# Replanned instruction orders, quarter-size weight broadcasts, four powers by logarithm and exponential, and idle matmuls at the start of a two-layer metaformer kernel

## Chip, cores and metric

The kernel runs on 8 cores of one Trainium2 chip. Each core works alone on two of the 16 images; there is no exchange between cores. The metric is the device time of the slowest core in microseconds (us). A smaller number is better.

## What is computed

The input is x, (16 images, 64 channels, 56 x 56 pixels), in float32. The reference, cut to its core:

```python
x = x + L0_conv(_ln_c(x))            # per-image mean -> small circuit -> sigmoid gate per channel
t = tokens(x)                        # one token per pixel, 64 channels
t = t + L0_ffn(_ln_t(t))             # softmax gate over 8 experts, top 2 kept; each expert is
                                     # gelu(t @ W1[e] + b1[e]) @ W2[e] + b2[e], hidden size 128
x = x + L1_conv(_ln_c(image(t)))     # four binarized 1x5 and 5x1 convolutions, dilation 1 and 2
t = tokens(x)
t = t + L1_ffn(_ln_t(t))             # the 1567 highest routed tokens of an image get
                                     # w * (gelu_tanh(t @ w1 + b1) @ w2 + b2); hidden size 256
```

Every layer starts with a normalization over the 64 channels of a pixel, so that 1 / sqrt(variance + eps) is needed for each pixel four times. All eight experts are evaluated for every token, and the ones outside the top 2 get weight 0.

## The kernel before

A core holds 128 rows: 2 images x 64 channels. The 3136 pixels of an image are cut into 7 chunks of 448 pixels, and a chunk into 4 tiles of 112. All stages of all chunks are named by a tuple, as ("up", chunk, expert), and a table written out by hand, TIMETABLE, gives each of them a number. The list ORDER is the stages sorted by that number, and each engine walks through ORDER and executes its own share of it. The numbers so set only the order of the work on each engine (and on the SP queue, which issues the DMAs); what is waited for are semaphores. Engines are in order: an instruction that waits holds up all that stands behind it on its engine.

The stages of a chunk k in layer L (1 to 4):

- **Normalization.** "tc": TensorE (PE) transposes and centres four tiles into a PSUM bank (L772). "sq": ScalarE (ACT) squares them (L683). "vsum": VectorE (DVE) sums them over the channels (L959). "rstd": GpSimd (POOL) raises the sums to the power -0.5 (L642). "mulT": DVE scales (L968). "back": PE transposes back (L781). "evac" (L692 with the sum over pixels in layer 1, L694 elsewhere) or "split" and "low" (layer 3) copy out of PSUM.
- **Circuit** (after layer 1): "circ_sum" (L985 to L987), two pairs of tiny matmuls, "circ_pow" on POOL (L646), and "x1", DVE's update of the seven chunks (L1002).
- **Experts.** "glog" are the gate's logits (L805); three gate groups of chunks 0, 1 to 2 and 3 to 6 run the top-2 selection on DVE (L1027 to L1050); "cw_rows" transposes a chunk's weights (PE, L814) and "cw_read" copies them out (ACT, L713). "store" writes them to DRAM (L607) and "cast" reads them back, each row for 64 partitions at once (L616): that is the weight broadcast, tile weight_bcast, in a ring of two chunks. For each expert then "up" (PE, L824), "gelu" (ACT, L728), "down" (PE, L833), "mulw" (DVE, L1061, output times broadcast weight) and "acc" (POOL, L651). "up" writes the banks up0 and up1 in turn (program names Z0, Z1, each two banks wide), "down" the banks O0 and O1.
- **Convolution**: "conv" (PE, L850, fp16 in two parts), "conv_read" (DVE, L1066). "prep_conv" (L946 to L950) makes the signs of the taps.
- **Last layer**: "fup", "fgelu", "fdown", "ffn" (L824, L728, L892, L734), "rlog" the routing logits (L860), "resid" (POOL, L657).
- **Selection**: the threshold of the top 1567 is found by ten digits of a radix search between DVE and PE (L1093 to L1107), then the mask, and per chunk "mask_wide" (ACT, L743), "out_spread" (PE, L901), "out_mul" (DVE, L1137), "out_add" (DVE L1143, POOL L662) and "out".
- **"idle"**: matmuls of zeros (L786) whose output nobody reads.

VS and RS, the sums of squares and their powers, are rings of four chunks. The function sets of ACT are loaded where a function needs another one, or ahead of that by a one-element activation at L672.

Of the kernel before, what the change touches and what calls it, by code (L numbers as in the profile page):

```python
# [14 lines left out]
P = 128  # L15
# [51 lines left out]
def const_tables():  # L67
# [18 lines left out]
    for m in range(16):  # L86
# [26 lines left out]
    },  # L113
    "back": {
# [30 lines left out]
    "conv": {
        (0,): 132.04, (1,): 139.88, (2,): 173.08, (3,): 162.48, (4,): 177.24, (5,): 191.89, (6,): 194.26,
    },
    "conv_read": {
        (0,): 133.73, (1,): 141.57, (2,): 174.77, (3,): 164.17, (4,): 178.93, (5,): 193.58, (6,): 195.95,
    },  # L150
    "cw_read": {
        (0,): 39.99, (1,): 60.05, (2,): 63.06, (3,): 86.63, (4,): 88.11, (5,): 90.12, (6,): 94.9,
    },
    "cw_rows": {
        (0,): 38.96, (1,): 58.81, (2,): 62.31, (3,): 85.92, (4,): 87.4, (5,): 88.88, (6,): 91.46,
    },
# [17 lines left out]
    },  # L174
    "evac": {
# [3 lines left out]
    },  # L179
    "fdown": {  # L180
        (0,): 184.07, (1,): 190.05, (2,): 200.17, (3,): 214.94, (4,): 209.83, (5,): 219.79, (6,): 223.84,
    },
    "ffn": {
        (0,): 186.06, (1,): 192.04, (2,): 202.16, (3,): 216.93, (4,): 211.82, (5,): 221.78, (6,): 225.83,
    },
    "fgelu": {
        (0, 0): 182.31, (0, 1): 180.68, (1, 0): 184.22, (1, 1): 187.58, (2, 0): 198.57, (2, 1): 189.83, (3, 0): 200.32,
        (3, 1): 206.7, (4, 0): 208.28, (4, 1): 205.61, (5, 0): 218.65, (5, 1): 217.56, (6, 0): 219.78, (6, 1): 222.7,
    },
    "fup": {  # L190
        (0, 0): 181.13, (0, 1): 179.61, (1, 0): 183.15, (1, 1): 186.51, (2, 0): 197.5, (2, 1): 188.03, (3, 0): 199.25,
        (3, 1): 205.46, (4, 0): 207.21, (4, 1): 204.54, (5, 0): 213.42, (5, 1): 212.5, (6, 0): 218.71, (6, 1): 221.63,
    },
    "gate": {
        (0,): 38.09, (1,): 57.58, (2,): 84.77,
    },
    "gate_both": {
        (0,): 37.11, (1,): 55.2, (2,): 81.84,
    },
    "gate_exp": {  # L200
        (0,): 35.11, (1,): 52.19, (2,): 78.7,
    },
    "gate_first": {
        (0,): 35.1, (1,): 52.76, (2,): 77.89,
    },
    "gate_max": {
        (0,): 34.69, (1,): 51.64, (2,): 77.08,
    },
    "gate_second": {
        (0,): 35.89, (1,): 53.82, (2,): 80.06,  # L210
    },
    "gate_sum": {
        (0,): 37.71, (1,): 56.58, (2,): 83.62,
    },
    "gelu": {
# [31 lines left out]
        (): 249.18,  # L247
    },
    "mask_count": {
        (): 247.82,  # L250
    },
    "mask_hits": {
        (): 246.87,
# [952 lines left out]
```

## Time and profile before

| | us |
|---|---|
| median of 3 runs | 275.25 |
| lowest and highest | 274.76, 275.33 |
| the profiled execution | 274.69 |
| its span, slowest core (core 5) | 272.3 |
| its span, fastest core (core 7) | 265.1 |
| PE busy in the span | 243.3 (89%) |
| DVE, ACT, POOL busy | 143.5, 126.9, 126.2 |

The profile is of one execution, and all its times are microseconds from the first instruction of the core. "Span" is from the first to the last instruction; the profiled execution lasted 2.4 us longer than it. The column PEclk (or "clock") is the TensorE clock that was granted, 1.00 for 2.4 GHz and 0.50 for 1.2 GHz. PEld is the loading of weights, which lies beside the matmuls. "Idle before" is the time for which the engine did nothing ahead of a group, with what ended it. A busy PE is not always useful: idle matmuls count as busy.

### The profile page before, as it was taken

The numbers are of one execution on the slowest core, as the hardware profiler recorded it, in microseconds if no ns is written. First come the engines' busy times: TensorE is split into PE (matmuls) and PEld (weight loads), VectorE is DVE, ScalarE is ACT, GpSimd is POOL, SyncE is SP. The second block draws the span as 40 slices with busy tenths as digits, with TensorE's granted clock in tenths as the row PEclk, the third lists the DMA queues.
The fourth block names the chain that finished last, engine by engine and source line by source line (L and its number), as shares of the span: only waits on it lengthen the run. The fifth ranks groups of instructions, "written<-read, shape, count | busy, mean of one in ns | idle before, by whom it ended". The sixth has DMA issues, their size and how long they took to land.

```text
span 272.3 us, 4009 instructions; the slowest of 8 cores (265.1 to 272.3 us)
## 1 busy us (share of the span) xinstructions
PE 243.3 (89%) x1365; PEld 118.2 (43%) x1365; DVE 143.5 (53%) x331; ACT 126.9 (47%) x176; POOL 126.2 (46%) x100
## 2 busy tenths in 40 slices
PE   3866799789998869999999999999999998968883
PEld 3843466344453224223234434343645654434452
DVE  1684553169444982533447665567334222766755
ACT  2551046535554926556553666526572664400041
POOL 5880322254727364665658636786742543000013
PEclk9987558968999988999999999999999999965555
DMA  6900000930099306844355600000000000000006
GB/s 159 289 9 4 0 0 4 206 68 0 16 239 222 74 5 167 207 117 116 86 135 135 137 2 0 2 1 2 0 0 2 0 2 0 2 0 0 0 2 235
DMA packets 10450, 18.00 MB, mean 66 GB/s; under 512 B 848, under 2 KB 10176, under 8 KB 10432
## 3 DMA queue, kind: packets, MB, share of 16 engines
q1 hardware_dynamic: 10288, 17.63, 26.6%
q8 instruction: 11, 0.18, 0.3%
q10 hardware_dynamic: 144, 0.13, 0.1%
q14 instruction: 7, 0.06, 0.1%
HBM read 15.95 MB, written 1.81 MB: 65 GB/s over the span
## 4 chain that ended last, share of the span: by engine, by line
PE 63%; DVE 13%; issue 9%; POOL 7%; DMA 5%; ACT 1%; SPq 0%; DVEq 0%; POOLq 0%
PE up L824 19%; PE bank_O L833 16%; PE bank_T L772 8%; POOL rstd L642 6%; PE bank_O L850 4%; PE bank_O L892 4%; PE bank_N L781 3%; DMA weight_bcast<-cw_scratch 3%; PE bank_N L876 2%; PE bank_N L805 2%; DVE select_hits L1096 2%; DVE select_count L1098 2%; DVE weighted L1061 1%; DMA const_early<-early 1%; PE bank_N L860 1%
## 5 line engine op out<-in xcount | busy, mean ns | idle before, releaser
L651 POOL TENSOR_TENSOR x<-x,weighted 128x448 f32<-128x448 f32 x56 | 63.7, 1138 | 46.4 <-DVE weighted L1061 45.1
L728 ACT ACTIVATE gelu<-up,w_first 128x896 f32<-128x896 f32 x56 | 56.2, 1005 | 44.1 <-PE up L824 26.0
L642 POOL TENSOR_TENSOR rstd<-var_sum,minus_half 112x8 f32<-112x8 f32 x28 | 46.7, 1674 | 41.2 <-DVE var_sum L959 41.1
L824 PE MATMUL up<-norm,w_first 64*128 64x448 f32 x224 | 59.4, 610 | 0.7 <-ACT gelu L728 0.7
L833 PE MATMUL bank_O<-gelu,w_more 128*64 128x448 f32 x224 | 56.4, 582 | 3.0 <-DVE weighted L1061 3.0
L1061 DVE SCALAR_TENSOR_TENSOR weighted<-bank_O,w_first,weight_bcast 128x448 f32<-128x448 f32 x56 | 38.1, 682 | 36.8 <-PE bank_O L833 29.6
L959 DVE TENSOR_REDUCE var_sum<-square 112x8 f32<-112x520 f32 x28 | 19.4, 692 | 36.3 <-ACT square L683 34.2
L824 PEld LDWEIGHTS up<-norm,w_first 64*128 64x128 f32 x224 | 17.7, 191 | 28.7 <-issue 27.2
L772 PEld LDWEIGHTS bank_T<-const_early,x 128*112 128x112 f32 x168 | 22.4, 198 | 13.2 <-issue 9.2
L772 PE MATMUL bank_T<-const_early,x 128*112 128x128 f32 x168 | 26.5, 307 | 1.1 <-DVE x L1002 1.1
L683 ACT ACTIVATE square<-bank_T 112x512 f32<-112x512 f32 x23 | 13.7, 597 | 26.6 <-PE bank_T L772 26.6
L833 PEld LDWEIGHTS bank_O<-gelu,w_more 128*64 128x64 f32 x224 | 11.4, 137 | 32.3 <-issue 31.3
L968 DVE SCALAR_TENSOR_TENSOR norm_tok<-bank_T,rstd 112x512 f32<-112x512 f32 x23 | 15.8, 687 | 12.9 <-POOL rstd L642 9.4
L662 POOL TENSOR_TENSOR x<-x,x_in 128x448 f32<-128x448 f32 x3 | 4.0, 1343 | 35.3 <-DVE x_in L1137 35.3
L781 PE MATMUL bank_N<-const_early,norm_tok 112*128 112x112 f32 x100 | 16.0, 287 | 4.0 <-DVE norm_tok L968 3.9
L781 PEld LDWEIGHTS bank_N<-const_early,norm_tok 112*128 112x128 f32 x100 | 11.1, 151 | 16.4 <-DVE norm_tok L968 9.7
L728 ACT ACTIVATE gelu<-up,w_more 128x896 f32<-128x896 f32 x14 | 13.9, 1006 | 7.5 <-issue 4.7
L743 ACT ACTIVATE mask_wide<-route_mask 112x512 f32<-112x512 f32 x7 | 4.3, 627 | 25.2 <-DVE route_mask L1132 23.6
L657 POOL TENSOR_TENSOR x<-x,norm 128x448 f32<-128x448 f32 x7 | 7.9, 1132 | 14.2 <-ACT norm L694 13.5
L824 PE MATMUL up<-norm,w_more 64*128 64x448 f32 x56 | 13.8, 581 | 0.0
L694 ACT ACTIVATE norm<-bank_N 128x448 f32<-128x448 f32 x14 | 7.6, 540 | 13.1 <-PE bank_N L781 13.1
L977 DVE TENSOR_TENSOR stack<-bank_N,stack 64x448 f16<-64x448 f32 x14 | 8.7, 622 | 6.8 <-ACT stack L700 6.7
(136 smaller groups left out, 256.9 us busy)
## 6 DMA issues: line engine op xcount, KB each, us to landing
weight_bcast<-cw_scratch SPq DMA_DIRECT2D x28, 448.0 KB, 6.7
x_in<-x SPq DMA_DIRECT2D x7, 224.0 KB, 6.3
out<-x SPq DMA_DIRECT2D x7, 224.0 KB, 2.0
w_more<-more SPq DMA_DIRECT2D x1, 611.5 KB, 9.7
w_first<-weights SPq DMA_DIRECT2D x1, 596.0 KB, 8.6
cw_scratch<-cw_rows SPq DMA_DIRECT2D x7, 28.0 KB, 6.2
const_late<-late SPq DMA_DIRECT2D x1, 132.0 KB, 7.2
const_early<-early ACTq DMA_DIRECT2D x1, 128.0 KB, 3.7
```

The source lines that it names most:

```text
L642: pool.tensor_tensor(RS[:, n % VS_RING, :], VS[:, n % VS_RING, :], HALF_NEG[0:TL, :], ALU.pow).then_inc(s_rs, 1)
L651: pool.tensor_tensor(chunk(X2, k), chunk(X2 if e else X1, k), TMP[:, slot(TMP_RING, "mulw", k, e), :], ALU.add).then_inc(s_acc, 1)
L683: act.activation(SQ[:, n % SQ_RING, :, 1:C + 1], flat("tc", layer, k)[0:TL, :].rearrange("p (g c) -> p g c", c=C), ACT.Square).then_inc(s_ ...
L728: act.activation(G[:, n % G_RING, :, :], Z[BANK[stage]][:, :, 0:T], func, bias=bias[:, e:e + 1]).then_inc(s_free[BANK[stage]], 1)
L772: last = pe.matmul(flat(*stage)[0:TL, j * P:(j + 1) * P], tile({1: X0, 2: X1, 3: X2, 4: X3}[layer], k, j), col["center"], start=True, stop ...
L781: last = pe.transpose(flat(*stage)[:, j * TL:(j + 1) * TL], NTK[:, slot(NT_RING, "mulT", layer, k), j * P:(j + 1) * P], ident[0:TL, 0:TL])
L824: last = pe.matmul(Z[BANK[stage]][:, i, 0:T], w[h, e, :], src[h, k * T:(k + 1) * T], start=True, stop=True)
L833: last = pe.matmul(flat(*stage)[C * i:C * i + C, 0:T], W2E[:, e, :], G[:, HIDDEN["gelu", k, e] % G_RING, i, :], start=True, stop=True)
L850: last = pe.matmul(flat(*stage)[g:g + 2 * CO, 0:T], CWS[:, hv, n, :], S3[:, i, r0:r0 + ROWS, c0:c0 + W], start=n == 0, stop=n == len(OFFSE ...
L959: dve.tensor_reduce(VS[:, n % VS_RING, :], SQ[:, slot(SQ_RING, "sq", layer, k), :, with_eps], AX.X, ALU.add).then_inc(s_vs, 1)
L968: dve.scalar_tensor_tensor(NTK[:, n % NT_RING, :].rearrange("p (g c) -> p g c", c=C), flat("tc", layer, k)[0:TL, :].rearrange("p (g c) -> ...
L1061: dve.scalar_tensor_tensor(TMP[:, n % TMP_RING, :], flat("down", k, e)[:, 0:T], col["b2c"][:, e:e + 1], BCW[:, q % BCW_RING, e, :], ALU.ad ...
```

## The change

1. All numbers of TIMETABLE are new, and with them the order on every engine. Stages "guess" and "newton" come in for (layer, chunk) = (1, 1), (1, 3), (1, 5) and (2, 0), and "rstd" goes for these four. "prep_conv" comes after the last layer-1 "mulT". cw_rows(0) comes after down(0, 0) instead of before it. glog(2) comes before down(0, 2). On PE cw_rows(3) comes after up(2, 3), up(2, 4), up(2, 5) and down(2, 1) instead of before them. tc(3, 0) moves from behind down(1, 7) to before up(1, 5). The last stage takes the chunks in the order 3, 2, 6, 0, 5, 4, 1 instead of 1, 0, 2, 5, 4, 3, 6. There are 54 idle matmuls in the table instead of 51.
2. A "cast" covers two experts instead of four: 56 DMAs of 224 KB instead of 28 of 448 KB, each pair with its own semaphore.
3. Four powers go by ACT and DVE: y = exp(-0.5 ln v), then y (1.5 - 0.5 v y y).
4. Eight idle matmuls run on PE ahead of everything else.
5. VS and RS hold all layers and chunks, so their ring waits go. Layer 1's transpositions use six buffers (the second halves of Z0 and Z1 are added), and the first "up" on each of Z0 and Z1 waits for the reads of that half.
6. The multiplication by 1/PIX ahead of the circuit goes (the circuit's ratio does not depend on it).

```diff
-SQ_RING, VS_RING, NT_RING, G_RING, TMP_RING = 2, 4, 3, 4, 3
+SQ_RING, NT_RING, G_RING, TMP_RING = 2, 3, 4, 3
+IDLE_FIRST = 8
 TIMETABLE = {
...
+    "guess": {
+        (1, 1): 8.33, (1, 3): 10.45, (1, 5): 13.65, (2, 0): 26.47,
+    },
+    "newton": {
+        (1, 1): 9.08, (1, 3): 13.24, (1, 5): 14.35, (2, 0): 27.53,
+    },
...
-EARLY_T, EARLY_N, OUT_BANKS = ("T", "Z0", "Z1", "O0"), ("N", "O1"), ("T", "N", "Z0", "Z1")
+EARLY_T, EARLY_N, OUT_BANKS = ("T", "Z0", "Z1", "O0", "Z0b", "Z1b"), ("N", "O1"), ("T", "N", "Z0", "Z1")
...
-        VS = sb("var_sum", [TL, VS_RING, TOK])
-        RS = sb("rstd", [TL, VS_RING, TOK])
+        VS = sb("var_sum", [TL, len(EPS), CHUNKS, TOK])
+        RS = sb("rstd", [TL, len(EPS), CHUNKS, TOK])
+        LN = sb("log_var", [TL, CHUNKS, TOK])
+        NW = sb("newton", [TL, TOK])
...
-                    k, h = piece
-                    n = place("cw_read", k)
+                    k, q = piece
+                    n, two = place("cw_read", k), slice(2 * q, 2 * q + 2)
                     sp.wait_ge(s_rowout[n % 2], 16 * (n // 2 + 1))
                     if n >= BCW_RING:
-                        done(sp, "down", *before(BCW_RING, "cw_read", k), 4 * h + 3)
+                        done(sp, "down", *before(BCW_RING, "cw_read", k), 2 * q + 1)
                     for i in range(2):
-                        rows = rows_out[k].rearrange("(e i) t -> i e t", i=2)[i, 4 * h:4 * h + 4, :]
-                        sp.dma_start(BCW[HALF[i], n % BCW_RING, 4 * h:4 * h + 4, :],
-                                     rows.unsqueeze(0).to_broadcast([C, 4, T])).then_inc(s_cast[n % 2][h], 16)
+                        rows = rows_out[k].rearrange("(e i) t -> i e t", i=2)[i, two, :]
+                        sp.dma_start(BCW[HALF[i], n % BCW_RING, two, :],
+                                     rows.unsqueeze(0).to_broadcast([C, 2, T])).then_inc(s_cast[n % 2][q], 16)
...
-                    n = place("vsum", layer, k)
-                    pool.wait_ge(s_vs, n + 1)
-                    if n >= VS_RING:
-                        done(pool, "tc", *before(VS_RING, "vsum", layer, k))
-                    pool.tensor_tensor(RS[:, n % VS_RING, :], VS[:, n % VS_RING, :], HALF_NEG[0:TL, :], ALU.pow).then_inc(s_rs, 1)
+                    pool.wait_ge(s_vs, place("vsum", layer, k) + 1)
+                    pool.tensor_tensor(RS[:, layer - 1, k, :], VS[:, layer - 1, k, :], HALF_NEG[0:TL, :], ALU.pow).then_inc(s_rs, 1)
...
-            table(ACT.Exp)
+            table(ACT.Ln)
...
+                elif name == "guess":
+                    layer, k = piece
+                    act.wait_ge(s_vs, place("vsum", layer, k) + 1)
+                    act.activation(LN[:, k, :], VS[:, layer - 1, k, :], ACT.Ln).then_inc(s_log, 1)
+                    act.wait_ge(s_log, place("guess", layer, k) + 1)
+                    act.activation(RS[:, layer - 1, k, :], LN[:, k, :], ACT.Exp, scale=-0.5).then_inc(s_guess, 1)
...
+            for _ in range(IDLE_FIRST):
+                pe.matmul(B["O1"][:, 0:T], IDLE[:, 0:P], IDLE[:, :], start=True, stop=True)
...
+                if stage[0] == "up" and TURN[stage] == first_up[b]:
+                    pe.wait_ge(s_free[b + "b"], sum(BANK[s] == b + "b" for s in BANK))
...
+                elif name == "newton":
+                    layer, k = piece
+                    y, v = RS[:, layer - 1, k, :], VS[:, layer - 1, k, :]
+                    dve.wait_ge(s_guess, place("guess", layer, k) + 1)
+                    link(dve.scalar_tensor_tensor(NW[:, :], y, -0.5, y, ALU.mult, ALU.mult))
+                    link(dve.tensor_tensor(NW[:, :], NW[:, :], v, ALU.mult))
+                    link(dve.scalar_tensor_tensor(y, NW[:, :], 1.5, y, ALU.add, ALU.mult))
...
-                    link(dve.tensor_scalar(YM[:, 0:1], YM[:, 0:1], 1.0 / PIX, None, ALU.mult))
...
-                    dve.wait_ge(s_cast[q % 2][e // 4], 32 * (q // 2 + 1))
+                    dve.wait_ge(s_cast[q % 2][e // 2], 32 * (q // 2 + 1))
```

## Rows read from the trace of the kernel before

**Rows 1.** The list of cores: span and mean granted clock.

```profile
core 5: 272.3 us, clock 0.885
core 7: 265.1 us, clock 0.926
```

**Rows 2.** Stretches of core 5: length, busy (x) of PE, PEld, DVE, ACT, POOL, PEclk, DMA.

```profile
37.00:60.00 23.00, 20.12 (x91) 10.04 (x91) 10.31 (x30) 12.74 (x17) 8.30 (x6) 0.80 0.39 82
...
80.00:100.00 20.00, 15.97 (x80) 5.95 (x80) 15.70 (x29) 11.39 (x14) 10.75 (x9) 1.00 0.58 120
...
110.00:215.00 105.00, 105.00 (x676) 41.41 (x674) 52.30 (x82) 58.82 (x74) 63.65 (x52) 1.00 0.25 59
```

**Rows 3.** Stretches of core 5 after two gaps of PE, columns as before.

```profile
56.50:63.00 6.50, 6.50 (x26) 3.89 (x24) 4.40 (x12) 3.20 (x4) 3.59 (x4) 0.50 0.08 16
...
101.00:103.50 2.50, 2.50 (x10) 0.89 (x8) 1.28 (x2) 0.53 (x1) 2.36 (x3) 0.50 0.04 11
```

**Rows 4.** The timeline of core 5 in layer 1: start, length, what, idle before.

```profile
8.10 8.06 POOL L642 TENSOR_TENSOR rstd<-var_sum,minus_half 112x8 f32<-112x8 f32 x5 [3.85 <-DVE var_sum L959]
...
19.90 0.69 DVE L968 SCALAR_TENSOR_TENSOR norm_tok<-up,rstd 112x512 f32<-112x512 f32 x1 [0.91 <-POOL rstd L642]
...
22.35 0.16 DVE L985 TENSOR_REDUCE circ_small<-sums 128x1 f32<-128x7 f32 x1 [1.77 <-ACT norm L692]
```

**Rows 5.** PE at its start, two stretches of core 5, and idle matmuls later (timeline).

```profile
4.50:8.00 3.50, 3.50 (x16) 3.50 (x17) 0.69 (x1) 0.60 (x1) 0.00 (x0) 1.00 0.85 188
8.00:10.00 2.00, 2.00 (x19) 1.99 (x17) 0.74 (x2) 1.20 (x2) 1.90 (x2) 1.00 0.99 295
...
28.07 3.57 PE L786 MATMUL bank_O<-idle_work 128*128 128x448 f16 x9
```

**Rows 6.** The timeline of core 5 around the first power of layer 2.

```profile
29.56 1.27 DVE L1002 SCALAR_TENSOR_TENSOR x<-norm,circ_small,x_in 128x448 f32<-128x448 f32 x2
29.72 2.62 POOL L642 TENSOR_TENSOR rstd<-var_sum,minus_half 112x8 f32<-112x8 f32 x1 [4.65 <-DVE var_sum L959]
```

**Rows 7.** ACT on core 5: the first small exponential (timeline), table loads at L672.

```profile
37.97 0.26 ACT L706 ACTIVATE gate_exp<-logits 112x64 f32<-112x64 f32 x1 [1.51 <-DVE logits L1028]
...
L672 ACT ACT_TABLE_LOAD x4: 1283/1283/1283, 1.2 to 188.0; - x4
```

**Rows 8.** The timeline of core 5 from the first "up" to the first broadcast's use.

```profile
37.09 3.36 PE L824 MATMUL up<-norm,w_first 64*128 64x448 f32 x8
...
37.27 1.64 POOL L642 TENSOR_TENSOR rstd<-var_sum,minus_half 112x8 f32<-112x8 f32 x1 [4.94 <-DVE var_sum L959]
...
37.71 0.23 DVE L1028 TENSOR_TENSOR logits<-logits,gate_small 112x64 f32<-112x64 f32 x1
...
45.85 2.60 SPq L616 DMA_DIRECT2D weight_bcast<-cw_scratch  x4
...
54.80 1.28 DVE L1061 SCALAR_TENSOR_TENSOR weighted<-bank_O,w_first,weight_bcast 128x448 f32<-128x448 f32 x2 [3.13 <-DMA weight_bcast<-cw_scratch]
...
55.63 1.18 PE L833 MATMUL bank_O<-gelu,w_more 128*64 128x448 f32 x4 [2.88 <-DVE weighted L1061]
```

**Rows 9.** The timeline of core 5 in the gate of chunks 3 to 6.

```profile
94.33 1.14 DVE L1041 TENSOR_TENSOR gate_sel<-gate_sel,gate_small 112x256 f32<-112x256 f32 x1
...
95.50 0.43 DVE L1042 TENSOR_TENSOR gate_sel<-gate_sel 112x256 f32<-112x256 f32 x1
...
99.73 0.55 PE L814 MATMUL bank_N<-const_early,cw 112*16 112x112 f32 x4 [1.97 <-DVE cw L1050]
```

**Rows 10.** Landing of the broadcasts (core 5), and core 7's PE at the first use.

```profile
DMA to landing us min/median/max: 4.9/6.7/11.6
...
51.86 0.97 PE L833 MATMUL bank_O<-gelu,w_more 128*64 128x448 f32 x4 [1.57 <-DVE weighted L1061]
```

**Rows 11.** The chain of waits, one "up" of the full part: start, length.

```profile
151.99 0.95 PE up L824 x4
```

**Rows 12.** Groups by line of core 5: busy, mean ns.

```profile
L1137 DVE TENSOR_TENSOR x_in<-x_in,up 128x448 f32<-128x448 f32 x3 | 1.9, 617 | 0.1
```

More of the change, by code:

```diff
@@ L135 @@
     },
     "circ_vec_read": {
-        (): 23.15,
+        (): 21.18,
     },
     "circ_z": {
-        (): 21.76,
+        (): 19.79,
     },
     "circ_z_read": {
-        (): 22.11,
+        (): 20.14,
     },
     "conv": {
-        (0,): 132.04, (1,): 139.88, (2,): 173.08, (3,): 162.48, (4,): 177.24, (5,): 191.89, (6,): 194.26,
+        (0,): 117.98, (1,): 129.13, (2,): 134.41, (3,): 181.73, (4,): 186.69, (5,): 192.88, (6,): 191.41,
     },
     "conv_read": {
-        (0,): 133.73, (1,): 141.57, (2,): 174.77, (3,): 164.17, (4,): 178.93, (5,): 193.58, (6,): 195.95,
+        (0,): 119.6, (1,): 130.75, (2,): 136.03, (3,): 183.35, (4,): 188.31, (5,): 194.5, (6,): 193.03,
@@ L193 @@
     },
     "gate": {
-        (0,): 38.09, (1,): 57.58, (2,): 84.77,
+        (0,): 35.55, (1,): 52.07, (2,): 84.92,
     },
     "gate_both": {
-        (0,): 37.11, (1,): 55.2, (2,): 81.84,
+        (0,): 34.58, (1,): 50.25, (2,): 79.54,
     },
     "gate_exp": {
-        (0,): 35.11, (1,): 52.19, (2,): 78.7,
+        (0,): 32.63, (1,): 47.08, (2,): 75.07,
     },
     "gate_first": {
-        (0,): 35.1, (1,): 52.76, (2,): 77.89,
+        (0,): 32.62, (1,): 47.28, (2,): 75.63,
     },
     "gate_max": {
-        (0,): 34.69, (1,): 51.64, (2,): 77.08,
+        (0,): 32.2, (1,): 46.16, (2,): 74.25,
@@ L245 @@
     },
     "mask": {
-        (): 249.18,
+        (): 244.23,
     },
     "mask_count": {
-        (): 247.82,
+        (): 242.87,
     },
     "mask_hits": {
-        (): 246.87,
+        (): 241.92,
     },
     "mask_rest": {
-        (): 248.27,
+        (): 243.32,
     },
     "mask_ties": {
-        (): 247.81,
+        (): 242.86,
     },
     "mask_wide": {
-        (0,): 250.87, (1,): 250.23, (2,): 251.68, (3,): 253.77, (4,): 253.13, (5,): 252.32, (6,): 254.58,
+        (0,): 247.37, (1,): 250.25, (2,): 245.92, (3,): 245.28, (4,): 249.44, (5,): 248.81, (6,): 246.73,
@@ L303 @@
     },
     "route_rank": {
-        (): 218.85,
+        (): 214.23,
     },
     "route_sign": {
-        (): 218.05,
+        (): 213.27,
     },
     "rstd": {
[4 rows of a table removed]
[4 rows of a table added]
     },
     "select": {
-        (0,): 220.49, (1,): 223.95, (2,): 226.79, (3,): 229.3, (4,): 231.81, (5,): 234.32, (6,): 236.83, (7,): 239.34,
-        (8,): 241.85, (9,): 244.36,
+        (0,): 215.87, (1,): 219.33, (2,): 221.84, (3,): 224.35, (4,): 226.86, (5,): 229.37, (6,): 231.88, (7,): 234.39,
+        (8,): 236.9, (9,): 239.41,
@@ L390 @@
 Z_USERS, O_USERS = ("up", "fup"), ("down", "conv", "fdown")
-EARLY_T, EARLY_N, OUT_BANKS = ("T", "Z0", "Z1", "O0"), ("N", "O1"), ("T", "N", "Z0", "Z1")
+EARLY_T, EARLY_N, OUT_BANKS = ("T", "Z0", "Z1", "O0", "Z0b", "Z1b"), ("N", "O1"), ("T", "N", "Z0", "Z1")
 N_USERS = ("circ_z", "circ_vec", "glog", "cw_rows", "rlog", "sign_count", "digit_count", "mask_count", "ties")
-BANKS = ("T", "N", "Z0", "Z1", "O0", "O1")
+BANKS = ("T", "N", "Z0", "Z1", "O0", "O1", "Z0b", "Z1b")
 def banks():
@@ L414, in banks @@
         elif name == "idle":
-            b = min(BANKS, key=lambda g: last[g])
+            b = min(BANKS[:6], key=lambda g: last[g])
             bank[s], turn[s] = b, uses[b]
@@ L538, in metaformer @@
         s_rowout = [sem(f"cw_stored{q}") for q in range(2)]
-        s_cast = [[sem(f"cw_wide{q}{h}") for h in range(2)] for q in range(2)]
+        s_cast = [[sem(f"cw_wide{n}{q}") for q in range(E // 2)] for n in range(2)]
         s_out = [sem(f"out_stored{k}") for k in range(CHUNKS)]
@@ L563, in flat @@
             b = BANK[stage]
-            return Z[b][:, 0, :] if b in Z else B[b]
+            return Z[b[:2]][:, len(b) - 2, :] if b[0] == "Z" else B[b]
         def full(engine, *stage):
@@ L750, in _ @@
             pe.wait_ge(s_fill, 1)
+            for _ in range(IDLE_FIRST):
+                pe.matmul(B["O1"][:, 0:T], IDLE[:, 0:P], IDLE[:, :], start=True, stop=True)
+            first_up = {b: min(TURN[s] for s in BANK if s[0] == "up" and BANK[s] == b) for b in Z}
             def turn(*stage):
-                need(pe, s_free[BANK[stage]], TURN[stage])
+                b = BANK[stage]
+                need(pe, s_free[b], TURN[stage])
+                if stage[0] == "up" and TURN[stage] == first_up[b]:
+                    pe.wait_ge(s_free[b + "b"], sum(BANK[s] == b + "b" for s in BANK))
             for name, *piece in ORDER:
@@ L953, in _ @@
                     layer, k = piece
-                    n = place("vsum", layer, k)
                     dve.wait_ge(s_sq, place("sq", layer, k) + 1)
-                    if n >= VS_RING:
-                        dve.wait_ge(s_rs, place("rstd", *before(VS_RING, "vsum", layer, k)) + 1)
                     with_eps = slice(0, C + 1) if layer in (1, 3) else slice(1, C + 2)
-                    dve.tensor_reduce(VS[:, n % VS_RING, :], SQ[:, slot(SQ_RING, "sq", layer, k), :, with_eps],
+                    dve.tensor_reduce(VS[:, layer - 1, k, :], SQ[:, slot(SQ_RING, "sq", layer, k), :, with_eps],
                                       AX.X, ALU.add).then_inc(s_vs, 1)
+                elif name == "newton":
[5 more added lines that the diff above has]
+                    link(dve.scalar_tensor_tensor(y, NW[:, :], 1.5, y, ALU.add, ALU.mult))
                 elif name == "mulT":
@@ L963, in _ @@
                     n = place("mulT", layer, k)
-                    dve.wait_ge(s_rs, place("rstd", layer, k) + 1)
+                    if ("newton", layer, k) not in ORDER:
+                        dve.wait_ge(s_rs, place("rstd", layer, k) + 1)
                     if n >= NT_RING:
                         full(dve, "back", *before(NT_RING, "mulT", layer, k))
-                    rs = RS[:, slot(VS_RING, "vsum", layer, k), :].unsqueeze(2).to_broadcast([TL, TOK, C])
+                    rs = RS[:, layer - 1, k, :].unsqueeze(2).to_broadcast([TL, TOK, C])
                     dve.scalar_tensor_tensor(NTK[:, n % NT_RING, :].rearrange("p (g c) -> p g c", c=C),
```

75 lines of the change are left out of this document (37 added, 38 removed), and 153 rows, old and new, of the table TIMETABLE.

## Prediction

> **What bounds the kernel now.** I read the list of cores first: spans run from 265 to 272 us, and the longer ones have the lower granted clock [rows 1]. The slowest core gives the kernel's time, so I argue on core 5 and use core 7, which runs the same program, as its control. The table of stretches came next. From 110 to 215 us TensorE (PE) is busy in every microsecond at full clock [rows 2]; no order of the same work shortens that. Before it, between 37 and 100 us, PE stands idle for 23.0 - 20.1 = 2.9 us in the first part and 20.0 - 16.0 = 4.0 us in the last [rows 2]. Each long gap there is followed by a stretch at 0.50, the lower of the two levels, 1.2 GHz [rows 3]: about 6.8 us long after the first gap (56.3 to 63.1) and about 3.3 us after the second. Half of each is lost: 3.4 and 1.65. So what can be won lies ahead of 110 us: the head up to the first expert, the first broadcast, and the last gate group. Behind 237 us the radix selection is a chain between DVE and PE that the change leaves alone.
>
> **The head, to x1.** Layer 1 has seven powers on GpSimd (POOL), back to back but for one wait: the first five take 8.06 us [rows 4], 1.61 each. The change leaves POOL four and gives three to ACT (Ln, Exp) and DVE (three Newton instructions). Three fewer on the POOL chain is 4.8 us, the upper bound of the gain. But DVE then binds: behind the first sum, 6 sums and 7 scalings of 0.69 [rows 4] are 9.0 us, nine Newton instructions of about 0.2 (the small reduction at L985 took 0.16 and the next starts 0.04 later at best) add 1.8, together 10.8 against the 12.5 us from the first power at 8.10 to the end of the last scaling at 20.6. That wins 1.7. The eight idle matmuls come before the first real one. Now PE does 16 matmuls in its first 3.5 us and then 19 in 2.0 [rows 5], so it begins at half its rate although the clock column reads 1.00; the first tile group would take about 1.0 us less. The idle ones fit: nine of them at the lower clock took 3.57 us later on [rows 5], so eight are 3.2 us from about 1.2, and PE does nothing else before 4.5. Upper sum 2.7. prep_conv moves from among the layer-1 work to behind the last scaling on DVE; it is hidden under the last transposition and its copy, since DVE waits from 20.6 to 22.35 there anyway [rows 4] and prep_conv is 1.3 us. If that cover were gone it would cost 1.3. The two added tile buffers (Z0b, Z1b) let the six first groups run without waiting for scalings, and only keep PE ahead; the wait that the first "up" gets on them is long met. One DVE instruction of the circuit goes, 0.2. I take 2.2 + 0.2 = 2.4, bounds 1.0 to 3.0.
>
> **x1 to the first expert.** The power of (2, 0) took 2.62 us where the next took 1.64 [rows 6, 8]: it ran beside two x1 updates on DVE that read two SBUF operands. In its place: Ln and Exp, bounded by the small exponential of 0.26 [rows 7], and three Newton instructions, together 2 x 0.25 + 0.6 and four hand-overs of 0.07, or 1.4; one x1 update slips in. Gain 1.1, bounds 0.3 to 1.3. PE ran this stretch at half rate in either case (the gap of the circuit chain stays). Head: 3.5 us; the first "up" moves from 37.1 to 33.6.
>
> **A page against the trace.** At 37.71 a DVE subtraction with two SBUF operands ran under a running power (37.27 to 38.91) in 0.23 us, not held up [rows 8]. The Trainium skill, SBUF — State Buffer, section "SBUF: two separate sides", says that a VectorE instruction with two SBUF inputs and a GpSimd one lock each other out for a whole instruction; by it each Newton instruction could wait 1.64 behind a power. The trace shows such a hold beside POOL's wide additions [rows 9], so for the short ones the rule is a rival below.
>
> **Broadcasts two experts at a time.** Now one chunk is four DMAs of 448 KB, 2.60 us to issue, and the first use came 8.95 us after the first issue (45.85 to 54.80) [rows 8]; by then PE had run dry for 2.88 us. In the change the first use waits for two DMAs of 224 KB. Their landing is bounded by the quickest 448 KB DMA, 4.9, plus one issue of 0.6, and by the present 8.95 [rows 10]; I take 6.2, nearer to the first, as the bytes ahead of it are halved. Against that the new order puts down(0,0) ahead of cw_rows(0) on PE, so the rows wait for the first gelu: +1.4 (about one gelu and one pair). Net the weights come 1.3 us earlier relative to the first "up", and PE has about 1 us more ready work (the logits of chunk 2) before it needs them; the gap of 2.9 shrinks by 1.5 (bounds 0 and 2.9), because 1.4 is now spent waiting for the gelu. SP issues 56 instead of 28 DMAs; at no more than 0.65 each that is 36 us of SP, which mostly sleeps. A quarter serves two ups and two downs, some 3.7 us of PE work at 0.95 for an up [rows 11] and a little less for a down, and the first half was in after 8.95, issue and landing included, so a quarter adds under 4.5, and less where transfers queue and the fixed part is paid once: later quarters keep about ahead. **The clock behind it:** core 7 had a gap of 1.57 at the same wait and ran on at 1.00; core 5 had 2.88 and dropped [rows 10, 8, 3]. With the gap split I expect no drop: 3.4, bounds 0 and 3.4.
>
> **Gate group 2.** Of two gate instructions of the same size, one took 1.14 us beside a POOL addition and the next 0.43; when the gate was done PE had waited 1.97 [rows 9] and then ran at 0.50 for 3.3 us [rows 3]: 2.0 + 1.65, and 2 us of smaller gaps around it. The new order does three ups and a down before cw_rows(3) that came after it, some 3.7 us of PE work at 0.95 for an up [rows 11], enough for the wait and so for the drop; but DVE's holds remain, and may show elsewhere. I take 2.5 of 5.7, bounds 0 and 4.
>
> **From 110 to the end.** Same instructions, PE full: 0. The powers of layers 2 to 4 stay on POOL; their rings are gone, so nothing waits for them. In the last stage the order of chunks becomes 3, 2, 6, 0, 5, 4, 1, and chunks 2 and 6 share a bank: the transposition of 6 waits for the product of 2, 0.62 [rows 12]. I take -0.7, bounds -1.5 and 0.3 (the route chain may end a little earlier or later against the last "fdown").
>
> **Sum.** 2.4 + 1.1 + 1.5 + 3.4 + 2.5 - 0.7 = 10.2. A new order has new gaps, and a long one cost up to 3.4 of clock; I take half of that off, 1.7: 8.5. The profiled execution lasted 274.69 us (span 272.3 and 2.4 around it), 0.56 below the median of the runs: 275.25 - 8.5 = 266.7. Core 7, without clock drops behind 37 us, shows what the low end may be: its 265.1 less the head (3.5) and half of its gaps (about 1) is 260.6, and with 3.0 for what lies around the span 263.6. The measurement of this kernel tells 0.2%, 0.55 us, from no change.
>
> **Rivals.** (a) Forecast, 0.60: 266.7, own range 264.2 to 269.2. (b) The gap is only moved: the slowest core again waits over 2 us for the broadcast or the gate and drops its clock; then 3.4 + 1.5 + 2.5 of the sum are lost, head and tail remain with 2.8: 272.4. For it: the drops differ from core to core, and the slowest of eight counts; against: the shorter first DMA. 0.17. (c) No core drops behind 40 us: 263. 0.11. (d) DVE's Newton steps are held by the powers: three steps lose about 1.2 each, 270.3. For it the hold beside the wide addition [rows 9], against it the 0.23 us under a power [rows 8]. 0.05. The Trainium skill, SBUF — State Buffer, speaks for it as told above. (e) Slower: ACT's function sets. A table load is 1.28 us [rows 7]. If Ln and Exp are not in one set, each of the four guesses needs two loads, 8 x 1.28 = 10.2 us, and ACT's next square or copy, which DVE and PE wait for, queues behind them: 266.7 + 10.2 = 276.9. It decides from about seven loads on the path. Before no Ln is shown; square, copy and Exp ran on one load until 38 us, which speaks for filler functions in each set. 0.04. The Trainium skill, ScalarE: Activation LUTs, section "Table sets: the hidden batching unit", lists a set with both exp and ln; by it the case does not arise, and by its 2.66 us for a whole switch the price would be 21 us. (f) The idle matmuls and guesses do nothing and the rest cancels, within 0.2%: 0.03.
>
> Faster: a, b, c, d, 0.93; same 0.03; slower 0.04. The range 262.5 to 271.5 takes in a, c and d and the better part of b.
>
> **What would show it.** Right: first group of matmuls in about 1.04 us, the x1 updates at 23.1 instead of 25.5, one table load up to the first gelu, first "up" near 33.6, first weighted product near 50, no stretch at 0.50 between 50 and 100 us, PE full from about 100. Wrong: more than two table loads ahead of the first gelu; Newton instructions above 0.5 us; PE gaps over 2 us between 45 and 100 with a clock of 0.50 behind them; a first landing above 8 us.

## The result and the profile after

| | us |
|---|---|
| changed kernel, median of 4 runs | 271.25 (270.82 to 272.47) |
| kernel before, median of 4 runs beside it | 275.29 (274.76 to 275.48) |
| ratio, 95% interval | 0.9865 (0.982 to 0.991) |
| profiled execution, its span on the slowest core (core 2) | 270.95, 269.2 |

The change makes the kernel faster by 4.0 us; the forecast was 8.5 (266.7). Single executions of a kernel run several per cent longer, with a lower granted clock on one half of the cores; the ratios leave them out, and the medians given here would move by 0.2 at most without them. The list of cores, against [rows 1]: eight spans that once reached from 265.1 to 272.3 now lie within 3.0.

```profile
core 0: 266.2 us, clock 0.903
...
core 2: 269.2 us, clock 0.893
...
core 4: 268.1 us, clock 0.887
```

The first place to look is ScalarE's timeline in the head of core 2 (start, length, what, idle before). The forecast had one table load there. It shows eight:

```profile
1.18 1.28 ACT L682 ACT_TABLE_LOAD   x1 [1.18 <-PEq L1228]
...
9.14 0.20 ACT L699 ACTIVATE log_var<-var_sum 112x8 f32<-112x8 f32 x1
9.36 1.28 ACT L701 ACT_TABLE_LOAD   x1
10.65 0.21 ACT L701 ACTIVATE rstd<-log_var 112x8 f32<-112x8 f32 x1
10.77 0.58 ACT L693 ACTIVATE square<-bank_O 112x512 f32<-112x512 f32 x1
...
11.85 1.28 ACT L699 ACT_TABLE_LOAD   x1
13.15 0.21 ACT L699 ACTIVATE log_var<-var_sum 112x8 f32<-112x8 f32 x1
13.37 1.28 ACT L701 ACT_TABLE_LOAD   x1
```

L699 is the logarithm and L701 the exponential. The first load (1.18) serves the first logarithm, each exponential has a load ahead of it, and each later logarithm another: seven more than the one at the start. Squares and copies run behind either load. That they are on the path is read from the chain of waits in the same stretch (start, length, what; the piece called "issue" that begins at 13.41 is the load of 13.37 in the timeline):

```profile
11.85 1.28 ACT L699
13.15 0.21 ACT log_var L699
13.41 1.26 issue
...
16.92 1.28 ACT L699
18.21 0.21 ACT log_var L699
18.44 1.28 ACT L701
19.73 0.22 ACT rstd L701
...
31.94 1.28 ACT L699
33.23 0.21 ACT log_var L699
33.46 1.28 ACT L701
```

Six whole loads and 0.63 of the seventh (10.03 to 10.65) lie on this chain: 8.3 us. The loads of layer 1 show on the other engines as two waits of core 2:

```profile
19.97 0.17 DVE L988 SCALAR_TENSOR_TENSOR newton<-rstd 112x8 f32<-112x8 f32 x1 [2.68 <-ACT rstd L701]
...
21.33 1.01 PE L806 MATMUL bank_O<-const_early,norm_tok 112*128 112x112 f32 x4 [3.96 <-DVE norm_tok L999]
```

Behind that PE gap the granted clock is 0.50, from 21 to 30 us. The first x1 update comes at 28.7 (forecast 23.1, and 25.2 to 26.1 on the cores before), the first "up" at 39.2 (forecast 33.6, before 37.1 on core 5 [rows 8]).

From there the changed kernel catches up. DVE and PE around the first broadcast, against [rows 8]:

```profile
54.87 0.68 DVE L1091 SCALAR_TENSOR_TENSOR weighted<-bank_O,w_first,weight_bcast 128x448 f32<-128x448 f32 x1 [1.17 <-DMA weight_bcast<-cw_scratch]
```

```profile
55.70 0.97 PE L858 MATMUL bank_O<-gelu,w_more 128*64 128x448 f32 x4 [0.56 <-DVE weighted L1091]
...
65.64 0.91 PE L839 MATMUL bank_N<-const_early,cw 112*16 112x112 f32 x4 [3.00 <-DVE logits L1038]
...
104.03 0.55 PE L839 MATMUL bank_N<-const_early,cw 112*16 112x112 f32 x4 [0.71 <-DVE cw L1080]
```

The broadcast was issued at 49.75 and used at 54.87: 5.12 instead of 8.95, and PE's gap there is 0.56 instead of 2.88. Gate group 2 holds PE for 0.71 instead of 1.97 [rows 9]. Gate group 1, which the prediction did not look at, holds it for 3.00: its last product (L1080) ended at 65.36, and DVE's short read of the logits (L1038), which frees the bank, 0.14 later. The stretches of core 2, with the columns of [rows 2]:

```profile
64.00:71.00 7.00, 5.36 (x18) 2.22 (x19) 3.36 (x9) 1.54 (x2) 3.90 (x3) 0.57 0.12 37
...
80.00:100.00 20.00, 17.94 (x98) 8.13 (x96) 13.93 (x28) 13.03 (x17) 11.14 (x10) 1.00 0.36 93
100.00:110.00 10.00, 9.16 (x50) 3.22 (x48) 6.02 (x9) 6.18 (x8) 5.20 (x6) 1.00 0.05 16
110.00:215.00 105.00, 104.11 (x706) 47.52 (x708) 52.35 (x84) 57.04 (x75) 66.84 (x54) 1.00 0.29 71
```

A drop of the clock still follows a gap (0.57 as the mean of 64 to 71 us), at another place. Behind 80 us there is none.

### The profile page after: what moved, and what is told of

It reads as the page before. It is cut to its first block, busy times and chain, and to the rows that moved or that the text cites. A ratio compares the mean times of both kernels' runs of the same rounds, so it can differ in the third digit from the quotient of the medians.

```text
span 269.2 us, 4049 instructions; the slowest of 8 cores (266.2 to 269.2 us)
## 1 busy us (share of the span) xinstructions
PE 237.6 (88%) x1376; PEld 120.9 (45%) x1376; DVE 146.7 (54%) x342; ACT 134.5 (50%) x191; POOL 119.1 (44%) x96
## 4 chain that ended last, share of the span: by engine, by line
PE 65%; DVE 18%; ACT 7%; issue 5%; DMA 4%; POOL 1%; SPq 0%; DVEq 0%; ACTq 0%
PE up L849 19%; PE bank_O L858 15%; PE bank_T L797 8%; PE bank_N L806 4%; PE bank_O L875 4%; PE bank_O L917 4%; DVE weighted L1091 2%; PE bank_N L885 2%; PE bank_N L901 2%; PE bank_N L830 2%; DVE select_hits L1126 2%; DVE select_count L1128 2%; DMA weight_bcast<-cw_scratch 2%; DVE norm_tok L999 2%; PE bank_N L839 1%
## 5 line engine op out<-in xcount | busy, mean ns | idle before, releaser
L745 ACT ACTIVATE gelu<-up,w_first 128x896 f32<-128x896 f32 x56 | 54.5, 1005 | 41.3 <-PE up L849 24.1
L652 POOL TENSOR_TENSOR rstd<-var_sum,minus_half 112x8 f32<-112x8 f32 x24 | 39.4, 1643 | 57.9 <-DVE var_sum L981 57.9
L858 PE MATMUL bank_O<-gelu,w_more 128*64 128x448 f32 x224 | 51.6, 563 | 3.6 <-DVE weighted L1091 2.6
L849 PE MATMUL up<-norm,w_first 64*128 64x448 f32 x224 | 54.0, 592 | 0.0
L1091 DVE SCALAR_TENSOR_TENSOR weighted<-bank_O,w_first,weight_bcast 128x448 f32<-128x448 f32 x56 | 37.3, 681 | 25.0 <-PE bank_O L858 21.0
L849 PEld LDWEIGHTS up<-norm,w_first 64*128 64x128 f32 x224 | 19.5, 192 | 23.3 <-issue 21.7
L797 PEld LDWEIGHTS bank_T<-const_early,x 128*112 128x112 f32 x168 | 21.0, 188 | 11.9 <-issue 8.0
L858 PEld LDWEIGHTS bank_O<-gelu,w_more 128*64 128x64 f32 x224 | 13.0, 136 | 29.7 <-issue 28.4
L797 PE MATMUL bank_T<-const_early,x 128*112 128x128 f32 x168 | 24.5, 291 | 1.6 <-DVE norm_tok L999 1.2
L672 POOL TENSOR_TENSOR x<-x,x_in 128x448 f32<-128x448 f32 x3 | 4.3, 1448 | 37.4 <-DVE x_in L1167 37.4
L760 ACT ACTIVATE mask_wide<-route_mask 112x512 f32<-112x512 f32 x7 | 4.3, 628 | 26.0 <-DVE route_mask L1162 23.5
L811 PE MATMUL bank_T<-idle_work 128*128 128x448 f16 x33 | 13.2, 527 | 0.0
L917 PE MATMUL bank_O<-gelu,w_more 128*64 128x448 f32 x56 | 12.1, 551 | 0.4 <-ACT gelu L745 0.4
```

Source lines behind the costliest of these rows:

```text
L652: pool.tensor_tensor(RS[:, layer - 1, k, :], VS[:, layer - 1, k, :], HALF_NEG[0:TL, :], ALU.pow).then_inc(s_rs, 1)
L745: act.activation(G[:, n % G_RING, :, :], Z[BANK[stage]][:, :, 0:T], func, bias=bias[:, e:e + 1]).then_inc(s_free[BANK[stage]], 1)
L797: last = pe.matmul(flat(*stage)[0:TL, j * P:(j + 1) * P], tile({1: X0, 2: X1, 3: X2, 4: X3}[layer], k, j), col["center"], start=True, stop ...
L849: last = pe.matmul(Z[BANK[stage]][:, i, 0:T], w[h, e, :], src[h, k * T:(k + 1) * T], start=True, stop=True)
L858: last = pe.matmul(flat(*stage)[C * i:C * i + C, 0:T], W2E[:, e, :], G[:, HIDDEN["gelu", k, e] % G_RING, i, :], start=True, stop=True)
L917: last = pe.matmul(flat(*stage)[C * i:C * i + C, 0:T], FW2[:, h, :], G[:, HIDDEN["fgelu", k, h] % G_RING, i, :], start=h == 0, stop=h == F ...
```

## Experiments

My theory after this reading: the seven added table loads cost about what they last, and the rest of the change does what the prediction says or more. The rival: the loads fill waits that would be there anyway, and the missing 4.5 us lie in the new order's own gaps. "One-set kernel" is the changed kernel with the first edit below. All kernels were timed beside the kernel before, which had medians of 275.13, 275.70 and 275.20 in the three groups of runs. The interval of a ratio is 0.6 to 1.7 us wide to either side, and a difference between two groups carries up to 0.6 more; so a step of 1 or 2 us is read from the trace too.

**The loads alone.** The set with both functions is loaded by hand; order, data and all other instructions stay.

```diff
...
+name = {ACT.Gelu: "gelu_and_others", ...}.get(func, "natural_log_exp_and_others")
+if loaded[0] != name:
+    act.preload_act_table_set(name)
...
```

> The changed kernel with one edit: ScalarE loads the one function set that holds both ln and exp for Ln, Exp and the gates' exponential, so the seven 1.28 us loads inside the four guesses go; order and everything else stay. Theory T (the loads are what the head lost): x1 starts at 23 to 24.5 us instead of 28.1 to 28.7, the first up at 33 to 35.5 instead of 39 to 40, time 265.5 to 267.5. Rival N (the Newton steps and their place in the order on VectorE cost it): Newton instructions still wait, x1 stays above 27, time above 270. Rival R (the later part takes back what the head wins, since weights and gate groups set the pace there): x1 early as in T, but time 268.5 to 270.5.

Measured: 263.83 us (263.38 to 265.49), ratio 0.9602 (0.9564 to 0.9639). ScalarE's timeline on its slowest core, core 5:

```profile
10.52 0.20 ACT L710 ACTIVATE log_var<-var_sum 112x8 f32<-112x8 f32 x1
10.75 0.21 ACT L713 ACTIVATE rstd<-log_var 112x8 f32<-112x8 f32 x1
...
12.62 0.21 ACT L710 ACTIVATE log_var<-var_sum 112x8 f32<-112x8 f32 x1 [0.25 <-DVE var_sum L995]
12.86 0.21 ACT L713 ACTIVATE rstd<-log_var 112x8 f32<-112x8 f32 x1
...
29.25 0.21 ACT L710 ACTIVATE log_var<-var_sum 112x8 f32<-112x8 f32 x1 [0.76 <-DVE var_sum L995]
29.50 0.21 ACT L713 ACTIVATE rstd<-log_var 112x8 f32<-112x8 f32 x1
```

The exponential starts 0.23 after the logarithm instead of 1.5, and ScalarE has 7 loads in the whole kernel instead of 14. The loads cost 271.25 - 263.83 = 7.4 us, and the theory stands. The time is below the 265.5 to 267.5 that I had expected from it: the loads cost more than my figure. x1 comes at 22.6 to 25.1 on the eight cores instead of 28.0 to 28.7, the first "up" at 31.0 to 34.1 instead of 38.8 to 40.0.

**The four powers back on GpSimd** in the changed kernel:

```diff
     "guess": {
-        (1, 1): 8.33, (1, 3): 10.45, (1, 5): 13.65, (2, 0): 26.47,
...
     "newton": {
-        (1, 1): 9.08, (1, 3): 13.24, (1, 5): 14.35, (2, 0): 27.53,
...
     "rstd": {
+        (1, 1): 8.33, (1, 3): 10.45, (1, 5): 13.65, (2, 0): 26.47,
...
-            table(ACT.Ln)
+            table(ACT.Exp)
```

> The changed kernel with the four guesses and Newton steps taken out and the four powers back on GpSimd, at the guesses' places in the order. T: no loads in the head, seven powers of 1.64 in a row, x1 at 24 to 25.5, first up at 34.5 to 37, time 267.5 to 269.5; that is faster than the changed kernel by 2 to 4, so the four guesses as compiled cost time. N: the same. R: x1 early, but time above 270.

Measured: 267.35 (266.87 to 268.01), ratio 0.9722 (0.9688 to 0.9756), just under the 267.5 to 269.5 expected. So the changed kernel would be 3.9 faster without its third part. The same part with one set is worth 267.35 - 263.83 = 3.5.

**Which power, and which loads.** Three kernels: one set with (2, 0) on GpSimd; one set with the three of layer 1 on GpSimd; the changed kernel, reloads and all, with (2, 0) on GpSimd. The edit of the first and third:

```diff
     "guess": {
-        (1, 1): 8.33, (1, 3): 10.45, (1, 5): 13.65, (2, 0): 26.47,
+        (1, 1): 8.33, (1, 3): 10.45, (1, 5): 13.65,
...
     "newton": {
-        (1, 1): 9.08, (1, 3): 13.24, (1, 5): 14.35, (2, 0): 27.53,
+        (1, 1): 9.08, (1, 3): 13.24, (1, 5): 14.35,
...
     "rstd": {
+        (2, 0): 26.47,
```

> The kernel with one table set loaded by hand, and the power of (2, 0) as one GpSimd instruction again; the three of layer 1 stay on ScalarE and VectorE. Nothing of the computation is left out. All four together are worth 3.5 us here (267.35 with all on GpSimd, 263.8 with none). By the prediction's terms the one power carries 1.1 and the layer-1 three carry 2.2, so this kernel gives 264.7 to 265.3, with x1 at 23 to 25 as in the one-set kernel and the first up 1 us later after it. If the chain behind x1 carries most of it, it gives 266 to 267; if nothing there matters, 263.8.

> The kernel with one table set loaded by hand, the three powers of layer 1 on GpSimd again, and that of (2, 0) alone on ScalarE and VectorE. Nothing of the computation is left out. By the prediction's terms this loses the 2.2 of layer 1 and gives 265.7 to 266.6, with x1 at 24.2 to 25.5. If the layer-1 chain is bound by VectorE's sums anyway and the guesses win nothing there, it gives 264 and x1 stays near 23.4.

> The changed kernel, with the power of (2, 0) as one GpSimd instruction again; its two table loads go with it, the five extra ones of layer 1 stay. Nothing of the computation is left out. If every load in the head costs about what it lasts (7.4 us for seven, 1.06 each), the two are worth 2.1, less the 1.1 that the quick power won: 269.8 to 270.6. If the loads of layer 1 cost nearly all of it (x1 came 4.5 to 5 us later with them, the first up 7), the kernel gives 271 to 272.

Measured: 265.75 (ratio 0.9659, 0.9605 to 0.9714), 265.68 (0.9674, 0.9613 to 0.9736) and 271.34 (0.987, 0.9811 to 0.993). The power of (2, 0) is worth 1.9 and the three of layer 1 are worth 1.9: together 3.8, where both at once gave 3.5. With intervals of 1.5 and more to either side the split is rough, but the traces show both parts: x1 comes at 24.5 in the middle of the cores without the three of layer 1 and at 23.5 with them, and the power of (2, 0) shortens the way from x1 to the first "up" (next section). The first result fell between its two expectations, since the one power is worth more than the 1.1 foreseen. The five loads of layer 1 cost 271.34 - 265.75 = 5.6, or 1.1 each. The third expectation missed: 271.3, where I had put 269.8 to 270.6, because the 1.9 of the quick power seems just to pay for its two loads; the interval of that comparison is 1.6 to either side. It came out at the number of the other case, though the loads of layer 1 carry 5.6 and not all of the 7.4.

**The idle matmuls ahead of the first real ones** taken away, in the changed kernel and in the one-set kernel.

```diff
-IDLE_FIRST = 8
+IDLE_FIRST = 0
```

> The changed kernel without the eight idle matmuls at the start. If they bring TensorE up to speed earlier, the second and third groups of matmuls run at half rate again until about 8 us; the loads hide that behind them, so x1 moves by 0 to 0.8 us and the time by 0 to +0.8. Rival: they do nothing at all, the groups keep their lengths.

> The kernel with one table set loaded by hand, without the idle matmuls ahead of the first real ones. Nothing of the computation is left out. If the idle matmuls are worth here what they were with the reloads in (2.0 us: the first groups and the head run at the upper clock), it gives 265.3 to 266.3, with x1 0.8 to 1.5 later and the rest in later stretches at clock 0.50. If they only covered a wait that the reloads had made longer, it gives 263.6 to 264.6.

Measured: 273.29 (0.9941, 0.9917 to 0.9964) and 265.53 (0.9638, 0.9613 to 0.9663). They are worth 2.0 and 1.7 (1.0 by the ratios, since the second kernel ran beside a slower kernel before); of the first I had expected at most 0.8, a miss. The second is inside what was expected. PE's timeline without them (core 4 of the second kernel), then with them (core 2 of the changed kernel):

```profile
4.52 2.02 PE L811 MATMUL bank_T<-const_early,x_in 128*112 128x128 f32 x8 [4.52 <-DMA const_early<-early]
6.34 2.92 PE L811 MATMUL up<-const_early,x_in 128*112 128x128 f32 x16
9.09 1.04 PE L811 MATMUL bank_O<-const_early,x_in 128*112 128x128 f32 x8
```

```profile
1.24 3.17 PE L770 MATMUL bank_O<-idle_work 128*128 128x448 f16 x8 [1.24 <-DVEq L958]
4.54 2.05 PE L797 MATMUL bank_T<-const_early,x_in 128*112 128x128 f32 x8
6.38 2.22 PE L797 MATMUL up<-const_early,x_in 128*112 128x128 f32 x16
8.62 1.10 PE L797 MATMUL bank_O<-const_early,x_in 128*112 128x128 f32 x8
```

On these two cores the first group takes 2.05 against 2.02; the second takes 2.22 instead of 2.92, and the third starts 0.5 earlier (8.62 against 9.09). Other cores differ in the first group. Without the idle matmuls it takes 2.02 on all eight cores of either kernel. With them it takes 1.16 to 2.05 in the changed kernel and 1.13 to 2.05 in the one-set kernel, where three cores are under 1.2, as core 2:

```profile
4.67 1.13 PE L811 MATMUL bank_T<-const_early,x_in 128*112 128x128 f32 x8 [0.26 <-DMA const_early<-early]
```

What sets it apart from the cores at 2.05 I did not find. x1 comes some 0.9 earlier in the middle of the eight cores (23.5 against 24.4). What is left of the 1.7, if anything, lies further on; I did not find its place.

**Two experts at a time**: alone in the kernel before, and taken back in the one-set kernel.

```diff
-rows = rows_out[k].rearrange("(e i) t -> i e t", i=2)[i, 4 * h:4 * h + 4, :]
+rows = rows_out[k].rearrange("(e i) t -> i e t", i=2)[i, two, :]
```

> The kernel before with one edit: broadcasts of two experts (56 DMAs of 224 KB), each quarter issued where its half was. Theory Q (the size of the first piece is what counts): the first weighted product comes 1.5 to 3 us after less than before (landing 6 to 7 us after the first issue instead of 7.6 to 9), TensorE's gap there shrinks under 1.5, the clock drop behind it goes on most cores, time 270.5 to 273.5. Rival O (the order is what matters, the pieces change nothing that ends last): 274.5 to 276.

> The kernel with one table set loaded by hand, with weight broadcasts of four experts again. Nothing of the computation is left out. If two-expert broadcasts are worth in this kernel what they were in the kernel before (4.3 us), it gives 267 to 268.5, with a PE stretch at clock 0.50 behind the first broadcast, and the first weighted expert 3 us later. If the earlier start of the first expert has made the broadcast less pressing, it gives 264 to 265.5.

Measured: 270.78 (0.9858, 0.981 to 0.9907) and 266.25 (0.9663, 0.9641 to 0.9686). The part is worth 4.3 in the old order (275.13 - 270.78) and 2.4 in the new one (1.7 by the ratios), between my two cases. The first weighted product came 8.3 us after the issue with four experts (one-set kernel, the middle of the eight cores), and 5.0 with two.

**The new order by itself**: powers on GpSimd, four-expert casts, no idle start; left are the orders, with three more idle matmuls in them, the rings, the two added buffer halves and the dropped multiplication. The edits are the three shown above in one kernel: the powers, IDLE_FIRST = 0, and the casts with `4 * q:4 * q + 4` and one issue for two of the new keys.

> The kernel after with three of its parts taken back: the four powers are GpSimd's power instructions again, the weight broadcasts carry four experts, and TensorE does nothing between its warm-up matmuls and its first real ones. Left are the new orders, the second ring and the sixth buffer. Nothing of the computation is left out. If the parts add up as the runs so far have them (pool powers -3.9 against after, idle matmuls +2.0, half casts +2 to +4), it gives 271.5 to 273.5: the new orders by themselves are worth 1.5 to 3.5 against before. If the orders themselves carry the gain and the casts are hidden in them, it gives 268 to 270. If the orders were planned around the other parts and lose without them, it gives 275 or more.

Measured: 270.39 (270.14 to 270.57), ratio 0.9814 (0.9793 to 0.9834): 5.3 below the kernel before, more than the 1.5 to 3.5 that I had taken from the other parts' sum. On all eight cores the granted clock is 1.00 from 80 to 110 us, and gate group 2 holds PE for 0.75 instead of 1.97. The stretches of its slowest core, core 3:

```profile
80.00:100.00 20.00, 18.05 (x95) 7.84 (x94) 14.53 (x29) 13.24 (x17) 10.37 (x9) 1.00 0.49 101
100.00:110.00 10.00, 9.12 (x50) 3.20 (x48) 5.64 (x8) 5.91 (x8) 5.80 (x5) 1.00 0.11 32
```

**The last stage in its old order**, in the one-set kernel (the keys of "mask_wide", "out_spread", "out_mul", "out_add" and "out" as the kernel before has them, all moved 4.95 earlier).

```diff
     "mask_wide": {
-        (0,): 247.37, (1,): 250.25, (2,): 245.92, (3,): 245.28, (4,): 249.44, (5,): 248.81, (6,): 246.73,
+        (0,): 245.92, (1,): 245.28, (2,): 246.73, (3,): 248.82, (4,): 248.18, (5,): 247.37, (6,): 249.63,
...
```

> The kernel with one table set loaded by hand, and the order of the last stage as the kernel before has it. Nothing of the computation is left out. The stretch from the router's last hit to the end was 42.1 before and 43.3 after on the slowest core. If the new order of the last stage costs this, the time is 262.5 to 263.3 against 263.8 for the one-set kernel, and the stretch is about 42. If the stretch is longer for another reason (more weight work left behind the router), the time stays at 263.6 to 264.2 and the stretch at 43.

Measured: 263.16 (262.41 to 266.07), ratio 0.9566 (0.9528 to 0.9604). By time alone the 0.7 against the one-set kernel is inside the intervals; the trace tells it. PE's timeline, the first product of the last stage of this kernel (core 4, span 260.7) and then of the one-set kernel (core 5, span 262.2):

```profile
250.14 1.01 PE L940 MATMUL bank_N<-const_early,mask_wide 112*128 112x112 f32 x4 [0.98 <-ACT mask_wide L774]
```

```profile
250.87 1.75 PE L940 MATMUL up<-const_early,mask_wide 112*128 112x112 f32 x8 [0.99 <-ACT mask_wide L774]
```

From there to the end it is 10.56 against 11.33 us. From DVE's last comparison of the routing logits (tile route_hit, ahead of the radix search) to the end it is 42.2 to 42.8 on the eight cores, against 43.1 to 43.3 on those of the one-set kernel. So the new order of the last stage costs about 0.8. This is the fastest kernel of the study, 12.5 below the one before it in the same group of runs and 8.1 below the changed kernel.

**The ledger.** From the kernel before (275.3): the order and what came with it to 270.4 (-4.9), the two-expert casts and the idle start to 267.35 (-3.0 together, where the casts alone were worth 4.3 in the old order and 2.4 in the one-set kernel and the idle start 1.7: the parts do not simply add up), the four powers to 263.83 (-3.5), seven table loads to 271.25 (+7.4).

## Why the prediction was wrong

**The step that failed** is in the head, on the four powers: "Before no Ln is shown; square, copy and Exp ran on one load until 38 us, which speaks for filler functions in each set. 0.04." The mechanism of rival (e) is what happened, and I gave it almost no chance. In the sum the loads stood at nothing. What was before me in the trace was one load for square, copy and Exp. It says nothing of whether the set that was loaded has Ln too, nor, if some set has both, whether that one would be loaded. The rival's place was right (seven loads behind the first, each some 1.28, with squares and norm copies queued behind), and so nearly was its price: 10.2 foreseen for eight, 7.4 measured for seven. The end on the other side, 276.9, did not come, because everything else brought 11.4 and not 8.5. That the measured 271.25 still lies just inside the stated range is luck: the range's upper end was put there for a moved gap, and the loads' 7.4 less the unforeseen part of the gain happens to end there. The Trainium skill, ScalarE: Activation LUTs, section "Table sets: the hidden batching unit", says that Ln followed by Exp takes one load. The trace of the changed kernel differs, with a load ahead of every one of the pair after the first; with the set of both loaded by hand the trace agrees with it. That page of the Trainium skill told of what the sets hold, and I took it for what would be loaded. The Trainium skill, same page, section "What ACT_TABLE_LOAD costs", has 1.28 us for a load, which the rows show, and 2.66 for a whole switch, which they do not: the exponential began 1.31 after the logarithm had ended (9.34 to 10.65).

**Head to x1, -2.4.** With the loads away x1 came at 23.5 in the middle of the cores, 0.4 behind the forecast of 23.1; the three guesses bring 1.0 at x1 and are worth 1.9 of time. The idle matmuls bring 0.9 at x1, near the 1.0 foreseen, but on most cores not where it was foreseen: the first group comes down to 1.2 or less on one core of the changed kernel and three of the one-set kernel, and stays at 1.5 to 2.05 on the others. Newton steps took 0.17 and were not held by the power beside them, so rival (d) is out (core 2 of the changed kernel):

```profile
11.10 0.17 DVE L989 TENSOR_TENSOR newton<-newton,var_sum 112x8 f32<-112x8 f32 x1
```

```profile
10.05 1.65 POOL L652 TENSOR_TENSOR rstd<-var_sum,minus_half 112x8 f32<-112x8 f32 x1 [0.23 <-DVE var_sum L981]
```

**x1 to the first expert, -1.1.** Mis-sized: 1.9 in time. In the one-set kernel seven of the eight cores take 8.8 or less from the first x1 update to the first "up", against 10.0 to 11.6 with this power on GpSimd.

**Broadcasts, -1.5.** The parts hold: use 5.12 after issue (6.2 foreseen), first issue 1.8 later against the first "up" (1.4 foreseen), PE's gap down by 2.3. **The clock behind it, -3.4.** Right for the gap of the broadcast on core 2, wrong for the stretch ("no stretch at 0.50 between 50 and 100 us"), though the sum did not suffer from it. In the changed kernel every core has a stretch at 0.50 between 36 and 70 us; on core 2 one of them lies behind the 3.00 of gate group 1. In the one-set kernel cores 1 and 4 have none there, and the slowest, core 5, has one of some 7 us. Core 4 of it, from 56 to 70, with the columns of [rows 2]:

```profile
56.00:70.00 14.00, 12.78 (x82) 6.96 (x84) 8.27 (x17) 6.65 (x10) 9.73 (x8) 1.00 0.56 135
```

Gate group 1 is held as group 2 was in [rows 9]. Two of VectorE's instructions of 0.29 take 1.13 beside GpSimd's wide addition, 1.7 of the 3.00. The first of them (core 2 of the changed kernel):

```profile
59.64 1.13 DVE L1067 TENSOR_TENSOR gate_sel<-logits,gate_small 112x128 f32<-112x128 f32 x1
60.81 0.29 DVE L1068 TENSOR_TENSOR gate_sel<-gate_sel,const_late 112x128 f32<-112x128 f32 x1
```

```profile
59.49 1.13 POOL L661 TENSOR_TENSOR x<-x,weighted 128x448 f32<-128x448 f32 x1 [2.72 <-DVE weighted L1091]
```

**Gate group 2, -2.5.** Right in kind: the wait is 1.97 on all eight cores before and 0.71 on all eight after. The drop behind it, which five of the cores before showed (3, 4 and 7 ran on at 1.00 behind the same 1.97), is gone. The order by itself brought 4.9 to 5.3, and this is the part of it that I can point to (1.3 of wait and, on core 5, the 1.65 of the drop); how the rest splits over the stretches I have not separated.

**From 110 to the end, +0.7.** Right in size for the last stage's new order, which costs 0.8. But from the last comparison of the routing logits to the end it is 43.3 after and 42.1 before, 1.2 more, and PE is idle for 0.9 between 110 and 215 where it had not been at all; both of these had been put at nothing.

**The allowance for new gaps, +1.7,** was not needed for the sum. The terms ahead of it made 10.2; without the loads the kernel gains 11.4.

## What to carry to other kernels

Before an operation is moved to ScalarE, look up which function sets the neighbours need and then count the load instructions in the program, for the set that holds all of them need not be the one that is loaded; if it is not, load it by hand (here 7.4 us for one edit). A fact that a trace of one function cannot show should keep a real chance when its price is larger than the whole gain. And where one part of a change hides the worth of another, take it out before judging the others: the quick power of (2, 0) is worth some 1.9 without its two loads and about nothing with them.

## What the runs showed of the hardware

- A table load took 1.28 us each time. Where ScalarE's logarithms and exponentials took turns, every one of them but the first had a load of its own, 14 in the kernel; with the set of both loaded by hand there were 7. Squares and copies ran behind either load without another.
- The first group of eight real matmuls took 2.02 us on all eight cores of each of the five kernels without idle matmuls ahead of it, and 1.13 to 2.05 us behind eight of them (changed and one-set kernel), from core to core, at a granted clock that reads 1.00 in either case.
- VectorE's 8-column instructions ran in 0.17 us beside a GpSimd power, while its 128-column ones took 1.13 us instead of 0.29 beside GpSimd's 448-column addition. The Trainium skill, SBUF — State Buffer, section "SBUF: two separate sides", has VectorE, with two SBUF inputs, and GpSimd, reading SBUF, lock each other out for a whole instruction: the trace agrees for the second kind and not for the first.
